# ScalarE's kv copy one pass earlier, VectorE's long parts and the dense passes placed anew, batches written out

### Which function is being tuned?

```python
x = x + gnn(layernorm(x), adj, W_msg, W_upd, bias)   # relu(x@W_upd + mean of neighbours' x@W_msg + bias)
y = layernorm(x)
q = (y @ Wq) * 128 ** -0.5                           # 8 heads of 128
kv_scores, ind = product_keys(y, Wq_pk, pk_keys)     # 16 rows a token and head, softmax weights
k = einsum('bnhk,bnhkd->bnhd', kv_scores, keys_table[ind])
v = einsum('bnhk,bnhkd->bnhd', kv_scores, values_table[ind])
x = x + causal_attention(q, k, v) @ Wo
```

### What does the change do?

Five edits. ScalarE's copy of `kv` goes ahead of the last pass of the slot's first group of passes instead of behind it. On VectorE, the first half of `gnn_msg` moves from slot 14 to the end of slot 13, and part 0 of `best_dense` moves from the start of the third slot of a preparation to the end of the second. `MIDDLE` gets another division of the same 160 passes. The loop over batches 1 to 14 is written out for every engine, with the batch number a constant.

```diff
 MIDDLE = [
-    SEVEN, FIVE, SIX, FOUR,
-    SEVEN, SIX, SIX, FIVE,
-    SIX, FIVE, SIX, SIX,
+    SEVEN, SIX, FIVE, FIVE,
+    SIX, SEVEN, FIVE, FIVE,
+    SEVEN, SEVEN, FOUR, FIVE,
     SIX, FIVE, FIVE, FIVE,
-    SEVEN, SIX, SEVEN, SEVEN,
-    SIX, FIVE, FIVE, FOUR,
-    SIX, FOUR, SEVEN, SIX]
+    SEVEN, SIX, SIX, SIX,
+    SEVEN, SIX, SIX, FOUR,
+    SIX, SIX, FIVE, FIVE]
...
-    def schedule(eng, first, batch):
+    def schedule(first, batch):
         first()
-        batch(0, first=True)
-        with eng.Fori(1, B - 1) as b:
-            batch(b)
-        batch(B - 1, last=True)
+        for b in range(B):
+            batch(b, first=b == 0, last=b == B - 1)
...
     # ScalarE
-                k = passes(b, k, w[0], first, last)
+                k = passes(b, k, max(w[0] - 1, 0), first, last)
                 if n != EXTRA_SLOT:
                     act.wait_ge(combined, b * TILES + gathers(n) + 1)
                     copy(kv[:, t, :], comb_ps[:, 0:2 * D]).then_inc(kv_copied, 1)
+                k = passes(b, k, min(w[0], 1), first, last)
...
     # VectorE
-        def gnn_msg(b, first_batch=False):
-            for i in range(2):
+        def gnn_msg(b, halves=(0, 1), first_batch=False):
+            for i in halves:
...
             after(a)
+            if 1 not in halves:
+                return
...
-                if o == 2:
-                    best_dense(group_d, 0)
                 k = passes(b, k, w[1], last)
...
                 if n == 14 and not last:
-                    gnn_msg(b + 1)
+                    gnn_msg(b + 1, (1,))
...
                 k = passes(b, k, w[3], last)
+                if n == 13 and not last:
+                    gnn_msg(b + 1, (0,))
...
+                if o == 1:
+                    best_dense(group_d, 0)
                 if o == 0:
                     rank_dense(of_d, group_d, 2)
```

More of the change, by code:

```diff
@@ L442, in batch @@
                 store(b)
-        schedule(sp, first, batch)
+        schedule(first, batch)
     @block.gpsimd
@@ L485, in batch @@
                         ).then_inc(gathered_end[c] if last and n == SLOTS - 1 else gathered[t], 16)
-        schedule(pool, first, batch)
+        schedule(first, batch)
     @block.tensor
@@ L805, in batch @@
                     project_dense(c)
-        schedule(pe, first, batch)
+        schedule(first, batch)
     @block.scalar
@@ L1028, in batch @@
                     take_headT_dense(c)
-        schedule(act, first, batch)
+        schedule(first, batch)
     @block.vector
@@ L1514, in batch @@
                     restart()
-        schedule(dve, first, batch)
+        schedule(first, batch)
     block_ctx.__exit__(None, None, None)
```

### Where does the old version spend its time?

How to read it: one execution, slowest core, us unless ns; L and a number is a source line. 1 busy time by engine, 2 the same in 40 slices (tenths; PEclk the granted TensorE clock), 3 DMA queues, 4 the chain that set the end, 5 groups by cost and what they waited for, 6 DMA issues and landing times.

```text
span 9141.0 us, 197626 instructions
## 1 busy us (share of the span) xinstructions
PE 8357.0 (91%) x55616; PEld 6715.8 (73%) x55616; DVE 7594.9 (83%) x33772; ACT 5770.7 (63%) x16755; POOL 6550.2 (72%) x6923
## 2 busy tenths in 40 slices
PE   6999999999999999989999999999999999999999
PEld 5777777777777777777777777777777777777777
DVE  7888888888888888888888888888888888888886
ACT  4666666666666666656666566665666666666666
POOL 5777676776767767677676776767767677676776
PEclk8999999999999999999999999999999999999999
DMA  4655656555565565655556565565655656556565
GB/s 140 214 185 187 200 185 212 185 188 197 183 208 185 192 199 185 207 183 196 191 184 212 179 202 189 184 208 180 205 184 183 210 182 201 185 186 208 179 212 172
DMA packets 470655, 1752.90 MB, mean 192 GB/s; under 512 B 123760, under 2 KB 141552, under 8 KB 371056
## 3 DMA queue, kind: packets, MB, share of 16 engines
q0 software_dynamic: 331776, 906.41, 32.3%
q1 hardware_dynamic: 137712, 832.82, 26.0%
HBM read 1734.54 MB, written 4.19 MB: 190 GB/s over the span
## 4 chain that ended last, share of the span: by engine, by line
PE 50%; DVE 35%; issue 7%; ACT 5%; DMA 1%; POOL 1%; DVEq 1%; ACTq 0%; POOLq 0%
PE dense_ps L606 25%; DVE wide L1325 11%; PE wideT_ps L592 7%; PE comb_ps L752 5%; DVE hits L1284 3%; ACT expo L880 3%; DVE onehot L1185 2%; DVE chosen L1197 2%; DVE onehot L1192 2%; PE front_ps L554 2%; PE score_ps L648 2%; PE comb_ps L582 1%; PE score_ps L636 1%; DMA tab<-in_extra 1%; PE probT_ps L654 1%
## 5 line engine op out<-in xcount | busy, mean ns | idle before, releaser
L481 POOL DMA_INDIRECT got<-in_table,rows x6912 | 6547.5, 947 | 2576.1 <-issue 2122.2
L606 PE MATMUL dense_ps<-tab,wideT 128*128 128x256 f32 x20480 | 4989.1, 387 | 20.4 <-DMA tab<-in_extra 18.4
L606 PEld LDWEIGHTS dense_ps<-tab,wideT 128*128 128x128 f32 x20480 | 3776.4, 193 | 715.7 <-issue 228.9
L1325 DVE SCALAR_TENSOR_TENSOR wide<-const_ps,rank,expo 128x128 f32<-128x128 f32 x10240 | 2862.9, 344 | 953.7 <-PE wideT_ps L592 653.0
L880 ACT ACTIVATE expo<-sim_d,shift 128x128 f32<-128x128 f32 x8192 | 2597.9, 391 | 304.7 <-DVE wide L1325 301.5
L812 ACT ACTIVATE wideT<-wideT_ps 128x512 f32<-128x512 f32 x2560 | 1515.1, 592 | 1463.8 <-PE wideT_ps L592 1459.4
L592 PE MATMUL wideT_ps<-ident,wide 128*128 128x128 f32 x10240 | 1579.5, 278 | 306.1 <-ACT wideT L812 297.1
L592 PEld LDWEIGHTS wideT_ps<-ident,wide 128*128 128x128 f32 x10240 | 1242.7, 143 | 560.6 <-issue 346.1
L752 PE MATMUL comb_ps<-got,spread 128*32 128x256 f32 x13824 | 837.4, 383 | 9.4 <-DMA got<-in_table,rows 9.4
L880 ACT ACTIVATE expo<-sim_x,shift 128x128 f32<-128x128 f32 x2048 | 649.8, 392 | 78.0 <-DVE wide L1325 77.8
L752 PEld LDWEIGHTS comb_ps<-got,spread 128*32 128x32 f32 x13824 | 406.4, 110 | 346.6 <-issue 78.8
(11 more groups left out here) (179 smaller groups left out, 7285.4 us busy)
## 6 DMA issues: line engine op xcount, KB each, us to landing
tab<-in_dense SPq DMA_DIRECT2D x512, 1024.0 KB
tab<-in_extra SPq DMA_DIRECT2D x256, 1024.0 KB
got<-in_table,rows POOLq DMA_INDIRECT x6912, 2.8
adj_i<-in_adj SPq DMA_DIRECT2D x16, 1024.0 KB
x_in<-in_x SPq DMA_DIRECT2D x16, 256.0 KB, 6.9
out<-fin SPq DMA_DIRECT2D x16, 256.0 KB
tab<-in_wqpk_t SPq DMA_DIRECT2D x1, 512.0 KB, 10.6
tab<-in_keys_t SPq DMA_DIRECT2D x1, 512.0 KB, 14.9
```

The costliest lines, as they stand in the source:

```text
L481: pool.indirect_dma_start(out=got[got_no(n)][:, g, :], out_offset=None, in_=table, in_offset=bass.IndirectOffsetOnAxis(ap=rows[:, t * GATH ...
L606: mm = pe.matmul(dense_ps[:, v * 2 * D:(v + 1) * 2 * D], wideT[k % 2][:, q * P:(q + 1) * P], tab[c % 2][:, key % KEYS, :], start=(begins a ...
L1325: last = dve.scalar_tensor_tensor(wide[k % 2][:, q, :], count_ps[:, v, :], rank1[:, COLUMNS[j][v], key:key + 1], expo[k % 2][:, q, :], ALU ...
```

### How fast was the old version?

| | before |
|---|---|
| time, median of 3 runs (lowest to highest) | 9134.44 us (9129.34 to 9146.46) |
| the profiled execution: its time, its span | 9143.0 us, 9141.0 us |
| TensorE busy, share of the span | 8357.0 us, 91% |
| VectorE busy | 7594.9 us, 83% |
| ScalarE busy | 5770.7 us, 63% |
| GpSimd busy | 6550.2 us, 72% |
| mean granted TensorE clock | 0.973 of full speed |
| one middle batch, 1789 to 2354 us | 565 us, TensorE busy 522.53 us in it |
| instructions in the trace | 197626 |

### What was predicted before the run?

TensorE, busy 8357 us of 9141 us, was taken to bound the kernel. Savings of 130 us (kv copy), 45 us (loop) and 75 us (wideT), 250 us at best, less 75 us for GpSimd, gave 8960 us, range 8850 to 9080 us.

### What happened to the run time?

The kernel now needs 2.4% less time.

The kernel after took 8920.02 us (median of 4 runs, 8916.42 to 8921.84), beside 9136.51 us for the kernel before on the same chip (9129.34 to 9146.46). The ratio is 0.9762, with a 95% interval of 0.9745 to 0.9779: 2.4% faster. The profiled execution has a span of 8914.6 us, 226.4 us less than before.

A forecast was written before the change was run, and what follows sets the result against it.

The forecast's parts named there:

- the term for the loop: At the loop's edge TensorE loses 45.1 us in 13 unexplained waits; writing the batches out should remove them, 45 us.
- the first batch, already written out: At the loop's edge: the first batch, already written out, ran without TensorE's waits of about 3.5 us.
- what the change can reach: On TensorE, busy 8357 us of 9141 us: the change can reach its idle time, 784 us, about 49 us a batch.
- I count 60%, about 130 us: Key transpose waiting for ScalarE's kv copy, 216.6 us in 216 waits: copying earlier saves 60%, the rest stays waiting for VectorE.
- The reading of the single wait: One 3.26 us TensorE wait: ScalarE waits 2.75 us for VectorE's wide, makes exponentials for 1.28 us, then copies kv.
- Should save a quarter, 75 us: TensorE's 297.1 us of waits for wideT: spreading gnn_msg and best_dense and dealing passes anew saves a quarter, 75 us.
- I take off 75 us: GpSimd's gathers and issue gaps take 8670 us, so part of the gain becomes waits for gathered rows: 75 us less gain.
- The way in which the time could have ended slower: New deal puts more passes in second slots, wide comes later, wideT waits grow 150 us: 9200 us; chance of slower 0.09.

### Why the prediction came out right, and which of its steps did not

The forecast was 8960 us with a range of 8850 to 9080 us; the kernel took 8920 us. The total was right, but it was put together from wrong parts, and that they met the measured time was in good part luck.

The main cause of the gain is that the batches are written out. That edit alone took the kernel from 9125.94 to 8939.07 us, 187 us, where the whole change gave 216 us. The forecast had "45 us" for it. This is the step that failed: the term for the loop was read from one row, TensorE's idle time at the edge (45.1 us in 13 waits), and the other costs of the loop were left out.

- The edge costs more than its wait. After 3.34 us of standing still, TensorE ran at a granted clock of 0.50, so its next matmuls took 3.78 us for 1.89 us; together the edge takes 9.64 us on TensorE with the loop and 3.54 us without, and VectorE stands still for 2.82 us there too. A kernel without the jump, but with the batch number still in a register, gained 93 us (ratio 0.99), about 6.7 us for each of 14 batches. The Trainium skill (Runtime: NRT & Kernel Launch, Instruction fetch mechanics) says that prefetch of instructions is sequential and that a taken branch to a far target stalls until the target's page is fetched. The trace agrees in where the pause stands and in that it goes with the jump; it shows no fetch as its cause.
- The loop's arithmetic costs as much again. With the register kept the ratio was 0.99, with constants 0.9797: 94 us, for 863 more instructions a batch, and it lies inside the batches (481.6 us from the fourth to the last kv copy of a batch with the register, 475.1 us with constants). The profile leaves register instructions out of every engine's busy time. At the one place that was compared, VectorE's gap ahead of a wait was 0.38 us with the register and 0.30 us with the constant. The Trainium skill (Perfetto Trace Analysis, Sequencer Loop) says that a sequencer reads one instruction after another, pushes engine instructions into a queue and starts control instructions itself. That fits the longer gap; how the 94 us divide over such gaps stays open.
- The forecast did see that the first batch, already written out, ran without the waits at the edge, but drew nothing more from it. In the kernel before, from the fourth kv copy of a batch to the last it took 478.3 us in the first batch and 482.0 us in the loop, and from there to the fourth copy of the next batch 78.5 us after the first and 85.2 us in the loop. Over 14 batches and 13 jumps that is an estimate of some 140 us, much nearer to the 187 us.

A second step failed under all of these terms: that TensorE's idle time, 784 us, "is what the change can reach". Of the 226.4 us that the span lost, 127.5 us are TensorE's busy time and 98.9 us its idle time, for the same number of matmuls. The mean granted clock rose from 0.973 to 0.984; an estimate from the two means puts some 104 us down to it.

"I count 60%, about 130 us" for the copy of kv was too much, and it was counted in the wrong place. The reading of the single wait was right: VectorE's wide comes late, and the pass after the copy needs the same wide. The share was wrong. With the copy moved alone, in the loop, the kernel gained 82 us; its wait fell by 215 us, but the waits for wideT and wide rose by 187 us together, and TensorE's whole idle time fell by only 11.6 us. The gain is in busy time, 80.0 us less: in the slot that was compared, the wait became 1.88 us for 3.26 us, the granted clock behind it 1.00 for 0.50, and the same eight matmuls took 1.89 us for 3.62 us. That all 80.0 us come in this way was not traced slot by slot. With the other edits in place the copy is worth about 40 us by the ratios to the kernel before (0.9806 without it, 0.9762 with it), again most of it busy time (41.4 of the 48.3 us between the two profiled spans).

"Should save a quarter, 75 us" for the deal of the passes and VectorE's moved parts failed. The kernel after with the old deal took 8913.9 us, so the deal gave nothing, and the wait for wideT did not fall by a quarter but went from 297.1 to 324.4 us. VectorE's long one-hot parts are as long as before (1749 ns, 1750 ns before); that in another slot they hold back another pass is likely, but not shown. The two moved parts have no run of their own. Beside the kernel that is only written out (8939.07 us), the one with the deal and the moved parts added took 8953.76 us, so the three together gave nothing there.

"I take off 75 us" for GpSimd's limit was right in kind. The gathers' busy time and gaps of issue, 8649 us after the change, fill nearly the whole span of 8915 us, TensorE's waits for gathered rows rose from 9.4 to 76.2 us, and a kernel with a quarter of the gathers left out was about 90 us faster; whether it is GpSimd's issuing or the transfers that hold was not separated. The Trainium skill (Perfetto Trace Analysis, Identifying the Most-Contended Engine) takes GpSimd's busy share as a fair measure of how near it is to its limit. Here that share was 73% while the gathers already held the kernel back, because the 0.30 us between two gathers are not counted as busy; the measurement decides. This limit may also be why the copy gives less with the batches written out than in the loop (40 us for 82 us); that was not run by itself.

The way in which the time could have ended slower, more waits for wideT under the new deal, did not come about: with the deal taken back the time was the same within the measurement, and the wait for wideT was 24 us shorter. In sum, the loop's term was 142 us too small, the copy's and the deal's together some 123 to 165 us too large, and these errors nearly cancelled.

### What carries over to other kernels?

Where a loop's body holds many waits that depend on the loop's number, count the whole loop, not the idle time at its edge: here the 45 us that the profile shows at the edge stood for 187 us, half from the jump with what follows it and half from the register arithmetic inside the batches, whose instructions no busy time contains. A stretch of the same kernel that is written out already, as the first batch here, gives a cheap estimate: some 140 us here. When a wait goes because one engine's instruction is moved ahead, ask what the same engines need next: if it is the same late result, most of the wait only changes its name. And look at the granted clock behind TensorE's long waits before you count idle time alone: here more than half of the gain, 127.5 of 226.4 us, was busy time of the same matmuls.

### What did the runs show of the hardware?

A pause of TensorE of 3.34 us at the jump back was followed by a granted clock of 0.50 for the next 3.60 us, so the edge took 6.1 us longer than the one without the pause, not 3.34 us. A pause of 3.26 us inside a slot was followed by 0.50 as well; where the same slot, with the copy of kv moved ahead, had a pause of 1.88 us, the granted clock stayed at 1.00. Writing 14 batches out showed no wait of its own: the row of 45.1 us at the batch's first matmul has no successor, and what TensorE waited for issue elsewhere came to 9.0 us in 30 waits after the change, against 0.2 us in one before:

```profile
PE dense_ps L604 <- issue: 9.0, 30, 0.4
```
